# Four large weights laid out by the host in the order of use, as contiguous tiles of 1 MB

## The edit

The host permutes Wq, Wk, Wv and Wo so that each load of the ring reads one contiguous 1 MB, 8 KB to a partition. Before, a load of Wq, Wk or Wv read 512 runs of 2 KB (four per partition, rows of 64 KB apart), and a load of Wo 128 runs of 8 KB. The order of loads, their size, their semaphores, the ring and all arithmetic stay.

```diff
--- before.py
+++ after.py
@@ -281,29 +281,18 @@
 
         @block.sync
         def _(sp):
-            rows = lambda w: w.rearrange("a b c f -> (a b c) f").rearrange(
-                "(g k p) (d m) -> d g p k m", p=128, k=PIECE, m=M)
-            wq, wk, wv = rows(Wq), rows(Wk), rows(Wv)
-
-            wo = Wo.rearrange("a b c f -> (a b c) f").rearrange(
-                "(p j h d) n -> d j p h n", p=PIX, j=CH, h=HP)
-
             def load(tile, g, src):
 
                 need(sp, lo_done, subs_before(tile) + 2 * g - 2 * SLOTS + 2)
                 sp.dma_start(ring[:, g, :], src).then_inc(arrived[g], 16)
 
-            def in_rows(tile, w, d):
+            def tile_rows(tile, w, d):
                 for g in range(4):
                     load(tile, g, w[d, g])
 
-            def out_rows(tile, d):
-                for j in range(CH):
-                    load(tile, j, wo[d, j])
-
             def qk(d):
-                in_rows((d, 0), wq, d)
-                in_rows((d, 1), wk, d)
+                tile_rows((d, 0), Wq, d)
+                tile_rows((d, 1), Wk, d)
 
             for h in range(2):
                 sp.dma_start(xt[:, h * FEAT // 2:(h + 1) * FEAT // 2], x[:, h * FEAT // 2:(h + 1) * FEAT // 2]).then_inc(x_in[h], 16)
@@ -312,22 +301,22 @@
             qk(1)
             with sp.Fori(2, DIM) as d:
                 qk(d)
-            in_rows(V_FIRST, wv, 0)
+            tile_rows(V_FIRST, Wv, 0)
             with sp.Fori(1, K_AT) as d:
-                in_rows(v_tile(d), wv, d)
-                out_rows(o_tile(d - 1), d - 1)
+                tile_rows(v_tile(d), Wv, d)
+                tile_rows(o_tile(d - 1), Wo, d - 1)
 
             sp.wait_ge(ln_centred, 2 * MAC // M)
             sp.dma_start(k_both[0:PIX], modes).then_inc(k_in, 16)
             with sp.Fori(K_AT, DIM) as d:
-                in_rows(v_tile(d), wv, d)
-                out_rows(o_tile(d - 1), d - 1)
+                tile_rows(v_tile(d), Wv, d)
+                tile_rows(o_tile(d - 1), Wo, d - 1)
 
             sp.wait_ge(ln_centred, DIM)
             sp.dma_start(endc, end_const).then_inc(end_in, 16)
             sp.dma_start(bias_q, conv_b[:, 0:SP16 * C]).then_inc(end_in, 16)
             sp.dma_start(ones, conv_b[:, SP16 * C:]).then_inc(end_in, 16)
-            out_rows(O_LAST, DIM - 1)
+            tile_rows(O_LAST, Wo, DIM - 1)
 
             for g in range(SG):
                 sp.wait_ge(tail["out"], g + 1)
@@ -1131,6 +1120,11 @@
     k = arrays["L1_conv_kernel"]
     k = k.view(np.float32).reshape(C, C, FOLD, P, FOLD, P, 2)
     arrays["L1_conv_kernel"] = np.ascontiguousarray(k.transpose(3, 5, 6, 0, 2, 4, 1).reshape(PIX, -1))
+    for n in ("L0_conv_Wq", "L0_conv_Wk", "L0_conv_Wv"):
+        w = arrays[n].reshape(4, PIECE, 128, DIM, M)
+        arrays[n] = np.ascontiguousarray(w.transpose(3, 0, 2, 1, 4)).reshape(DIM, 4, 128, PIECE * M)
+    w = arrays["L0_conv_Wo"].reshape(PIX, CH, HP, DIM, FEAT)
+    arrays["L0_conv_Wo"] = np.ascontiguousarray(w.transpose(3, 1, 0, 2, 4)).reshape(DIM, CH, 128, FEAT)
     by_col = lambda b: b.reshape(DIM, PIX, CH, HP).transpose(1, 3, 0, 2).reshape(128, DIM * CH)
     arrays["small_const"] = np.ascontiguousarray(np.concatenate(
         [by_col(arrays[f"L0_conv_b{n}"]) for n in "qkv"] +
```

## What the kernel has to compute

```python
xn = _ln(_gn(x), ln1_scale, ln1_bias)
q, k, v = (_proj_heads(xn, W, b) for W, b in ((Wq, bq), (Wk, bk), (Wv, bv)))
q_fft = jnp.fft.rfft2(_x_to_patch(q))
k_fft = jnp.fft.rfft2(_x_to_patch(k))
out = _patch_to_x(jnp.fft.irfft2(q_fft * k_fft, s=(P, P)))
out = _ln(out, ln2_scale, ln2_bias)             # over DIM = 32
o = (v * out).transpose(0, 2, 3, 1, 4).reshape(B, H, W, HEADS * DIM)
x = x + _patch_conv(o, Wo, bo) + _gn(x)
# second stage, short here: x + gelu(low modes filtered by a spectral kernel + 1x1 convolution)
```

## Baseline

| | |
|---|---|
| time, median of 3 (lowest to highest) | 1767.79 us (1765.96 to 1768.41) |
| profiled execution: time, span | 1768.51 us, 1766.7 us |
| granted TensorE clock, mean | 0.985 |
| busy share PE, DVE, ACT, POOL | 95%, 86%, 70%, 1% |
| bytes moved, mean rate | 544.51 MB, 308 GB/s |
| packets, of these of under 8 KB | 222724, 206004 |
| q/k stage, v/o stage, tail, roughly | 30 to 890, 900 to 1660, 1660 to 1767 us |

### Its profile

One profiled execution on the slowest core, in us unless ns is written; L12 is line 12 of the kernel. 1 busy time (PEld: TensorE's weight loads), 2 busy tenths in 40 slices (PEclk: granted clock), 3 DMA queues, 4 the chain that ended last, 5 costly groups with the idle time before them and its releaser, 6 DMA issues.

```text
span 1766.7 us, 23926 instructions
## 1 busy us (share of the span) xinstructions
PE 1676.5 (95%) x7286; PEld 1309.2 (74%) x7286; DVE 1521.1 (86%) x1580; ACT 1241.7 (70%) x1384; POOL 18.8 (1%) x26
## 2 busy tenths in 40 slices
PE   2999999999999999999989999999999998999988
PEld 2777777777777777777757777777777776777676
DVE  7888888888888888888798999998999987998673
ACT  4877777777777777777657777777777767777521
POOL 0000000000000000000000000000000000000021
PEclk9999999999999999999999999999999998999889
DMA  5999999999999999999859999999999999999600
GB/s 187 347 320 322 322 315 317 326 316 315 322 322 317 316 326 313 320 323 313 300 200 344 349 359 352 354 360 350 353 348 364 346 321 355 348 347 348 244 1 24
DMA packets 222724, 544.51 MB, mean 308 GB/s; under 512 B 8370, under 2 KB 8499, under 8 KB 206004
## 3 DMA queue, kind: packets, MB, share of 16 engines
q1 hardware_dynamic: 222420, 543.02, 89.0%
q10 hardware_dynamic: 288, 1.28, 0.2%
HBM read 543.22 MB, written 1.05 MB: 308 GB/s over the span
## 4 chain that ended last, share of the span: by engine, by line
PE 57%; DMA 19%; DVE 12%; issue 7%; ACT 5%; DVEq 0%; POOL 0%; SPq 0%; ACTq 0%; POOLq 0%
PE bank L908 15%; PE bank L910 15%; PE bank L909 15%; DMA ring<-in_L_conv_Wo 11%; DVE w_lo L652 8%; DMA ring<-in_L_conv_Wv 6%; ACT w_hi L367 4%; PE bank L938 2%; PE bank L927 2%; PE bank L933 2%; PE bank L943 2%; PE bank L944 2%; PE bank L1075 1%; DVE prod_re L763 1%; DVE prod_im L659 1%
## 5 line engine op out<-in xcount | busy, mean ns | idle before, releaser
L652 DVE TENSOR_TENSOR w_lo<-ring,w_hi 128x1024 fp32r<-128x1024 f32 x1024 | 1213.4, 1220 | 170.1 <-ACT w_hi L367 166.9
L367 ACT ACTIVATE w_hi<-ring 128x1024 fp32r<-128x1024 f32 x1024 | 1050.6, 1054 | 383.1 <-PE bank L910 202.7
L908 PE MATMUL bank<-w_hi,x_hi 128*128 128x512 f32 x1536 | 648.6, 422 | 19.8 <-DVE w_lo L652 19.6
L910 PE MATMUL bank<-w_hi,x_lo 128*128 128x512 f32 x1536 | 602.5, 392 | 0.0
L909 PE MATMUL bank<-w_lo,x_hi 128*128 128x512 f32 x1536 | 601.7, 392 | 0.0
L908 PEld LDWEIGHTS bank<-w_hi,x_hi 128*128 128x128 f32 x1536 | 290.1, 189 | 107.5 <-DVE w_lo L652 42.1
L909 PEld LDWEIGHTS bank<-w_lo,x_hi 128*128 128x128 f32 x1536 | 290.4, 189 | 78.8 <-issue 23.0
L910 PEld LDWEIGHTS bank<-w_hi,x_lo 128*128 128x128 f32 x1536 | 289.6, 189 | 62.8
L908 PE MATMUL bank<-w_hi,o_hi 128*128 128x512 f32 x512 | 213.6, 417 | 20.2 <-DVE w_lo L652 19.4
L909 PE MATMUL bank<-w_lo,o_hi 128*128 128x512 f32 x512 | 202.3, 395 | 0.0
L910 PE MATMUL bank<-w_hi,o_lo 128*128 128x512 f32 x512 | 201.9, 394 | 0.0
(11 more groups left out here) (139 smaller groups left out, 754.7 us busy)
## 6 DMA issues: line engine op xcount, KB each, us to landing
ring<-in_L_conv_Wq SPq DMA_DIRECT2D x128, 1024.0 KB, 5.8
ring<-in_L_conv_Wk SPq DMA_DIRECT2D x128, 1024.0 KB, 5.6
ring<-in_L_conv_Wv SPq DMA_DIRECT2D x128, 1024.0 KB, 7.2
ring<-in_L_conv_Wo SPq DMA_DIRECT2D x128, 1024.0 KB, 7.4
store<-in_L_conv_kernel SPq DMA_DIRECT2D x1, 2048.0 KB, 18.5
store<-in_end_const SPq DMA_DIRECT2D x1, 1556.0 KB
store<-in_x SPq DMA_DIRECT2D x2, 512.0 KB, 7.2
store<-in_L_conv_bo ACTq DMA_DIRECT2D x1, 1024.0 KB, 9.2
```

What stands on the lines that cost most here:

```text
L367: s_.activation(w_hi[:, u % SPLITS, :], ring[:, slot, bass.ts(u % 2, SUB * 512)], ACT.Copy).then_inc(hi_done, 1)
L652: v.tensor_tensor(w_lo[:, u % SPLITS, :], ring[:, u // 2, bass.ts(u % 2, SUB * 512)], w_hi[:, u % SPLITS, :].bitcast(f32), ALU.subtract).t ...
L908: t_.matmul(acc, a_hi, hi, start=start, stop=False)
L910: last = t_.matmul(acc, a_lo, hi, start=False, stop=stop)
```

## Expected

The prediction took weight transfers at 353 GB/s, DMA engines 0.97 busy, to bound the v/o stage. Saving 1.2 us on each of 31 pairs, 37 us, with nothing from the q/k stage, gave 1731 us, range 1720 to 1757.

## On the chip

Run time went down by 0.51%.

The kernel after takes 1759.02 us (median of 5, 1758.02 to 1762.3) against 1768.41 us (median of 5, 1765.96 to 1772.12). The ratio is 0.9949, with a 95% interval of 0.9933 to 0.9966: faster by about 9 us, a quarter of the 37 us forecast.

What follows compares the result with a forecast made beforehand.

Steps and rivals of the forecast that it cites:

- the 37 us forecast: V/o stage: 1.2 us saved on each of 31 pairs of tiles, 37 us in all.
- No gain from the q/k stage: Q/k stage: TensorE is busy for all of the 300 us at only 319 GB/s, so faster transfers gain nothing.
- What there was to win in the v/o stage: V/o stage: a pair takes 23.8 us of transfers against some 22.4 us of arithmetic, so 1.4 us a pair.
- 8 KB runs bring the v/o stage to 400 GB/s: V/o stage: with 8 KB runs alone transfers reach about 400 GB/s at full share, above the 375 GB/s needed.
- Faster, and not slower: Whole kernel: chance 0.87 of faster, 0.09 of within 0.2%, 0.04 of slower.
- Busy share per GB/s as a cost: DMA engines: 0.96/319 with 2 KB runs and 0.97/353 with half of each, solved to 0.00249 for 8 KB alone.
- The gain taken off for a full VectorE: V/o stage: VectorE at 97% gives some gain back, so 1.2 us a pair is counted of 1.4.
- The spectral kernel's stall stays: V/o stage: the stall around the 2 MB spectral kernel stays for the most part.
- A contiguous tile that loads the memory unevenly: Rival, v/o stage: transfers drop 3%, adding 0.7 us a pair, for 1790 us; any slower outcome had chance 0.04.
- A rate that hardly moves: Rival, v/o stage: run length is not the limit, giving 1765 us; an outcome within 0.2% had chance 0.09.

Runs made afterwards that it cites:

- the ring in half slots: The kernel after with its ring memory cut into eight 512 KB slots, each loaded contiguously and refilled once its own half is used: 1728.34 us, 0.9763 of before.

## Review

### Why the prediction was right in direction and wrong in mechanism and size

The main cause of the small gain: in the v/o stage, the only one that waits long for transfers, the limit was the turn of a 1 MB slot in a ring of four, and the new layout hardly shortens it. A slot took 7.37 us from issue to landing, 0.11 us until ScalarE began on it, 4.17 us until VectorE was done and 0.17 us until the next request, 11.82 us in all, against the 11.3 us that TensorE's pace wants (a pair of tiles, one of Wv and one of Wo, in 22.54 us, is two turns of the four slots); with contiguous tiles the four are 7.30, 0.11, 4.24 and 0.17 us, again 11.82. The pair went from 23.63 to 23.55 us. The proof is in the converse: the old layout, with the same ring memory loaded and used in pieces of 512 KB, took 1727.6 us (0.9771 of before, 0.9738 to 0.9805), and contiguous tiles on such a ring 1728.3 us. The layout was not needed for these 40 us or so; the ring was enough.

Point by point:

- **No gain from the q/k stage: right.** TensorE was busy for all of 300 us before and after, and both traces reach the v/o accumulation at 919.2 us. The layout did what it should to the transfers there (5.8 to 4.8 us for a load of Wq, 0.96 to 0.85 of the DMA engines at the same rate), to no effect on the time.
- **What there was to win in the v/o stage: right.** Forecast were 22.4 us a pair from matmuls every 0.229 us. With half of the bytes of each load left out the pair took 22.54 us, and with the ring in half slots too. The pair before was a little shorter than forecast (23.63 us, not 23.8), so 1.1 us a pair was there and not 1.4. The 37 us in all were real: the ring in half slots won some 40, part of it around the spectral kernel.
- **8 KB runs bring the v/o stage to 400 GB/s: the step that failed.** The prediction read 0.97 busy at 353 GB/s as a rate limit that longer runs would lift, over the 375 GB/s that TensorE's pace asks for. In the same 200 us the kernel after moved 358 GB/s at the same 0.97, and a load landed after 7.30 us instead of 7.37. The rate needed was there before the change: in the running kernel the old 2 KB runs moved 372 GB/s on the ring of half slots, at the pace of TensorE, and with idle engines and four loads in flight 387. So what the stage waited for was sized wrongly: it was the whole turn of one slot, its landing and its use, for which the prediction had no term, and not the length of the runs.
- **Faster, and not slower: right, but luck as far as the runs tell.** The 9 us did not come from the rise to 400 GB/s that the forecast rested on, and no run shows by what way the new layout gave them.
- **Busy share per GB/s as a cost: wrong as a method.** For 8 KB runs alone it gave 0.00249 per GB/s, 400 GB/s at full share. The kernel after shows 0.97/358, which is 0.00271 and 369 GB/s. Nor is such a figure a ceiling. The share also counts the time of lengthened packets: the mean 8 KB packet took 355 ns in the v/o stage and 314 ns with idle engines and four loads in flight. Alone, the DMA engines were 0.99 busy at 327 GB/s (2 KB runs, two loads in flight), and 1.05 at 387 (2 KB runs, four in flight). A share near 1 didn't mean that no more could be had.
- **The gain taken off for a full VectorE: not needed.** With the ring in half slots VectorE was busy for 381 of 400 us, and the pair still took 22.54 us.
- **The spectral kernel's stall stays: right** (34.1 and 34.4 us for that pair).
- **The rivals.** A contiguous tile that loads the memory unevenly did not appear: contiguous tiles and 8 KB runs 256 KB apart both gave 422 GB/s. "A rate that hardly moves", at 1765 us, came nearest to the outcome, and its reason, that the limit is not the run length, is what the old layout on the ring of half slots bears out (372 GB/s with 2 KB runs).

What makes up the turn of a slot was taken apart too. With loads of 512 KB, but ScalarE waiting for both halves, the kernel took 1751.7 us (0.9898, 0.9881 to 0.9916); with ScalarE beginning on the first half as soon as it was there, 1730.6 us (0.9786, 0.9756 to 0.9816). The refill of each half as soon as it is free added nothing clear of the noise (1728.3 us, 0.9763, 0.9738 to 0.9788). Of the step from 0.9949 to 0.9786, about two thirds (0.0112 of 0.0163) was thus that the first half of a slot waited for the second; the rest came with loading the slot in two pieces.

Open: where the 9 us of the change come from in detail. Contiguous Wv alone gave 0.9983 of before (0.9969 to 0.9996), some 3 us, and the other weights were not run one by one. Open too: why a 1 MB load takes 7.3 us in the v/o stage, and why the layout did not shorten that there, while it took a load of Wq from 5.8 to 4.8 us. With 2.5 loads in flight on average the stage moved 355 GB/s; with two in flight and idle engines the same contiguous loads landed after 4.9 us, at 414 GB/s. So transfers are slower beside the running kernel, and no run isolates the cause. Contention with the engines was bounded by the 372 GB/s reached beside them, not measured by itself. A ring with more slots of 1 MB was not run either.

The page "HBM Reference" of the Trainium skill (section "Specifications (TRN2)") gives about 358 GB/s as a core's share of the memory, and about 425 GB/s for a core that streams alone. The 355 GB/s of the v/o stage looks like the first of the two, but the runs agree with the second: 422 GB/s with four loads in flight and idle engines. The 372 GB/s of the running kernel on the ring of half slots lies above the first too.

### What to carry to other kernels

Before a transfer is made cheaper, add up the turn of its buffer (issue to landing, landing to first use, use to free, free to next issue) and compare it with what the pace of the arithmetic allows; if the sum has no slack, try the number and size of the pieces first: here they gave some 40 us and the layout 9. Let the consumer begin on a part of a load as soon as the part has landed: here that cost a semaphore for each half slot, eight instead of four, and was worth more than twice the change of layout. A DMA share of 0.97 is no proof of a rate limit; look for the rate that the same transfers reach when they are all that runs.

### What the runs showed of the hardware

- With idle engines and four loads in flight, contiguity beyond 8 KB a partition gave nothing: 422 GB/s for 1 MB tiles and for 8 KB runs 256 KB apart. The step from 2 KB to 8 KB runs was 387 to 422 GB/s with four loads in flight, but 327 to 414 with two: short runs suffered far more from a shallow queue.
- The median 8 KB packet took 309 to 313 ns in every stretch. What differed were the stretched packets: in the v/o stage of the kernel after 7% took over one and a half times that, and the mean was 355 ns; with four contiguous loads in flight and idle engines none did, and the mean was 314 ns. 2 KB packets with two loads in flight and idle engines showed 9% of stretched ones too, so it takes no compute engine to make them. But 8 KB packets with two contiguous loads in flight alone showed only 2%, and a mean of 317 ns, so the running kernel adds to them.
- On the same ring memory, loads of half the size were better, though their packets were shorter. The page "DMA: Bandwidth & Descriptors" of the Trainium skill (section "Measured (HBM→SBUF, 128 partitions, SWDGE, issued from GpSimd)") advises transfers of at least 1 MiB, for 75% of the peak rate or more. Here, with several loads in flight and a consumer waiting, 512 KB loads took the kernel from 1759.0 to 1728.3 us; the measurement decides for this case.
